# Loads of x, context and residual issued by GpSimd in a cross-attention kernel

## The chip, the core and the metric

The kernel runs on one core of one Trainium2 chip. Five engines work side by side, each through a queue of its own in program order: TensorE (matrix products into PSUM), VectorE, ScalarE, GpSimd and SyncE, which computes nothing and issues DMA transfers. Waits between engines go through semaphores. The metric is the device time of one execution in microseconds; lower is better.

## What is computed

For each of 32 batch elements, cross-attention with 20 heads of 16 channels from 256 positions of `x` to 116 text tokens, and a second, small attention to 4 image tokens whose scores are mixed with a cosine between the attended text and the image tokens. Cut to what matters:

```
q = heads(x @ W_q); k_t = heads(text @ W_k); v_t = heads(text @ W_v)       # x (32,256,320), text (32,116,512)
probs_t = softmax(q k_t^T * scale);  text_out = probs_t @ v_t
k_ip, v_ip = heads(ip @ W_k_ip), heads(ip @ W_v_ip)                        # ip: the last 4 tokens
sem = l2norm(probs_t @ text) . l2norm(ip)
probs_ip = softmax(q k_ip^T * scale + 0.5 * sem) * spatial_mask
out = (text_out + probs_ip @ v_ip) @ W_out + b_out + x
```

## The kernel before

Products are made in fp32 precision from two fp32r halves: each operand is split in a high and a low part (`xhi`, `xlo` of `x`; `chi`, `clo` of the context; `qhi`, `qlo`; `khi`, `klo`), and two or three products are added.

The kernel is written by hand, one queue per engine. The outer loop goes over passes `b` from -2 to 34, the inner one over ten steps `s`, one for each pair of heads ("unit"). In step `s` TensorE makes one piece of projection work for a neighbouring batch in the one shared PSUM bank `sharedP`, the scores of unit `s + 2`, the transposed scores of unit `s - 6` and the products with the values of unit `s - 7`. The pieces of a pass (line 62) are, in this order: the key rows of batch b+1, their transposes, OUT1 (the second half of the output projection) of b-3, Q01 (two thirds of the query projection) of b+2, PIP, TILE2 and TILES01 of b-2, VG (values and context products) of b+1, OUT0 of b-2, and Q2 (the rest of the query projection) of b+2.

TensorE needs the queries and keys stacked by pair of heads in `qs` and `ks`. SyncE copies them there, in four groups ("residues" 0 to 3, three copies each for the queries and three for the keys): `q_stack` waits for the low half of all queries (`q_low`, from GpSimd's `qlo`) and for the last use of the buffer (`st_mm`), `k_stack` for GpSimd's key blocks (`kd_ready`). The row maxima of the scores go the same way: VectorE finds them, TensorE transposes them, ScalarE puts them in `nmT` (line 663), and SyncE's `max_rows` (line 304) copies 20 rows of 1 KB into `qs`. The first transposed product of each half batch (line 508, units 0 and 5) waits for that copy.

GpSimd's pass is a fixed list: the rest of the low queries, the split of `x` for batch b+2 (`xhi` line 1032, `xlo` line 1034), the spread of the context blocks (1071), the key blocks for b+1 (1092, 1096 to 1103), `qlo` of Q01 (1082), `vbd` from the image values `viprep` (1111), the high part of the context of b+2 (1042), which waits for the VG product, its low part (1050), which waits for VectorE's `fsh` (905), the division `on_both` (1022) and the context's image columns and double (1059 to 1062). TensorE's piece Q01 of batch b+2 waits for `x_split`, which `xlo` raises.

The loads: `xT` (x transposed, 384 KB) and `cT` (context transposed, 240 KB) have two buffers each and are issued by `load_next`; `viprep` (the image values of a batch, repeated for the 20 heads, 200 KB) and `xn` (x for the residual, 320 KB) by `load_back`; the result leaves by `store` (320 KB). All of them stand in SyncE's queue between the query copies of residue 1 and of residue 2.

Of the kernel before, what the change touches and what calls it, by code (L numbers as in the profile page):

```python
# [36 lines left out]
P = 128  # L37
# [31 lines left out]
def cross_attention(nc, x, xt, ctxt, ipt, mask, wq, wk, wv, wki, wvi, wo,  # L69
# [7 lines left out]
    with ctx:  # L77
# [99 lines left out]
        c_in = [sem(f"c_in{i}") for i in range(2)]  # L177
        xn_in = [sem(f"xn_in{i}") for i in range(2)]
# [64 lines left out]

        def heads_of(t, u):

            pair = PAIR_AT[u]
            return t[:].rearrange("p (q h) z -> p q h z", q=QB)[:, :, 2 * pair:2 * pair + 2]
# [3 lines left out]
        def _(sp):  # L251
            def load_batch(b):
                sp.dma_start(xT[b % 2][:], xt[b]).then_inc(x_in[b % 2], 16)
                sp.dma_start(cT[b % 2][:], ctxt[b]).then_inc(c_in[b % 2], 16)

# [12 lines left out]

            def load_next(b):
                if not is_batch(b) or b < 2:  # L270
                    return
                sp.wait_ge(x_split, b - 1)
                sp.wait_ge(context_low, b - 1)
                load_batch(b)
# [32 lines left out]
            def load_back(b):  # L307
                if not is_batch(b):
                    return
                wait(sp, vbd_ready, b - 1)  # L310
                sp.dma_start(viprep[b % 2][:], vip_dram[b].unsqueeze(0).broadcast_to(
                    [H, N_IP, 2 * C])).then_inc(vip_in[b % 2], 16)
                if b >= 2:
                    sp.wait_ge(*free_of(OUT1, b - 2))
                sp.dma_start(xn[b % 2][:], x[b].rearrange("(q p) c -> p q c", p=P)).then_inc(
                    xn_in[b % 2], 16)
# [10 lines left out]
            for b in PASSES:  # L327
                if b == 0:
                    sp.wait_ge(vip_ready, 2)
                    sp.dma_start(vip_dram.rearrange("b n c -> (b n) c"),  # L330
                                 vip.rearrange("p l c -> p (l c)").bitcast(f32)).then_inc(vip_out, 16)
                    sp.wait_ge(vip_out, 16)
                q_stack(b + 1, 0)
                q_stack(b + 1, 1)
                if b == -1:
                    q_stack(b + 1, 2)
                    q_stack(b + 1, 3)
                    k_stack(b + 1, 0)
                    k_stack(b + 1, 1)
                    k_stack(b + 1, 2)  # L340
                    k_stack(b + 1, 3)
                    load_next(b + 3)
                    continue
                load_next(b + 3)
                store(b - 3)
                load_back(b - 1)
                q_stack(b + 1, 2)
                max_rows(b, 0)
                k_stack(b + 1, 0)
                k_stack(b + 1, 1)  # L350
                k_stack(b + 1, 2)
                q_stack(b + 1, 3)
                k_stack(b + 1, 3)
                max_rows(b, 1)
# [646 lines left out]
        def _(pool):  # L1001
# [24 lines left out]
            def split_x(b):  # L1026
# [3 lines left out]
                pool.wait_ge(x_in[b % 2], 16 * (b // 2 + 1))  # L1030
# [4 lines left out]

            def high_context(b):

                if not is_batch(b):
                    return
                pool.wait_ge(c_in[b % 2], 16 * (b // 2 + 1))  # L1040
                pool.wait_ge(*mm_of(VG, b - 1))
                g.tensor_copy(chi[:, :, 0:T], cT[b % 2][:, :, 0:T]).then_inc(c_high, 1)  # L1042
# [75 lines left out]
            for b in PASSES:  # L1118
# [10 lines left out]
                if b == -1:  # L1129
                    ip_context(0)  # L1130
                if b > -1:
# [9 lines left out]
                low_context(b + 2)  # L1141
                divide(b - 1)
                ip_context(b + 2)
# [44 lines left out]
```

## Time and profile before

| | us |
|---|---|
| median of 3 runs | 934.73 |
| lowest and highest | 933.69 and 938.44 |
| the profiled execution | 944.23 |
| its span, first to last instruction | 942.4 |

The profile is of one execution. It lists instructions with start and duration, the idle time before each and what ended it, and the clock that TensorE was granted as a share of 2.4 GHz. SPq is SyncE's queue: its durations are those of issuing, not of the transfer. PEld is TensorE's loading of weights, which overlaps its products. TensorE was granted 0.97 of full speed on average.

### The profile page before, as it was taken

The page shows a single profiled execution, that of the slowest core. Times are in us where ns is not written, and L with a number is a line of the kernel's source. Part 1 is how long each engine was busy: PE and PEld are TensorE (multiplying, and loading weights), DVE is VectorE, ACT ScalarE, POOL GpSimd, SP SyncE. Part 2 cuts the span into 40 slices and gives each one's busy share as a digit, 9 for nine tenths or more (in the row PEclk, how much of TensorE's full clock was granted, in tenths as well). Part 3 has the DMA queues.
Part 4 walks back from the last instruction along what each step waited for, and adds up shares of the span by engine and source line. Part 5 has one row for each costly group of instructions (what it writes and reads, how often), then busy time and mean ns, then how long its engine had stood idle before and what let it go on. Part 6 is the DMA issues. An engine that isn't in the chain of part 4 may idle for free.

```text
span 942.4 us, 24637 instructions
## 1 busy us (share of the span) xinstructions
PE 882.5 (94%) x6698; PEld 852.5 (90%) x6698; DVE 738.0 (78%) x3880; ACT 709.5 (75%) x2637; POOL 492.5 (52%) x578
## 2 busy tenths in 40 slices
PE   4679999989999999999999999999999999999995
PEld 4569999989999999989998999999999999999884
DVE  2747888878888788768887888888888888888883
ACT  3278887868887787778887888888878878888761
POOL 1644666535566555456654555666555556664110
PEclk9779999999999999999999999999999999999996
DMA  7435554435555444554543455554444555543310
GB/s 249 117 104 132 133 134 128 107 85 145 147 141 134 108 113 105 141 147 125 138 120 83 130 147 148 132 140 127 111 106 129 147 147 135 133 106 97 101 45 28
DMA packets 71256, 116.48 MB, mean 124 GB/s; under 512 B 15360, under 2 KB 45520, under 8 KB 71120
## 3 DMA queue, kind: packets, MB, share of 16 engines
q1 hardware_dynamic: 70592, 114.75, 46.6%
q8 instruction: 55, 0.90, 0.4%
q14 instruction: 81, 0.66, 0.2%
q10 hardware_dynamic: 528, 0.17, 0.1%
HBM read 41.79 MB, written 10.81 MB: 56 GB/s over the span
## 4 chain that ended last, share of the span: by engine, by line
PE 69%; DMA 8%; SPq 8%; DVE 6%; issue 4%; ACT 3%; POOL 2%; POOLq 0%; DVEq 0%; ACTq 0%
PE yP L522 23%; PE sharedP L391 14%; DMA qs<-nmT 8%; PE stP L508 7%; SPq L283 5%; PE scoresP L483 5%; PE sharedP L434 3%; PE sharedP L416 3%; PE sharedP L436 3%; PE sharedP L438 2%; PE sharedP L451 2%; PE sharedP L420 1%; PE sharedP L457 1%; ACT prob L654 1%; PE stP L495 1%
## 5 line engine op out<-in xcount | busy, mean ns | idle before, releaser
L522 PE MATMUL yP<-rhs,probT 116*128 116x138 f32 x2560 | 356.8, 282 | 0.0
L654 ACT ACTIVATE prob<-scoresP,nm 128x116 f32<-128x116 f32 x1280 | 351.9, 364 | 0.0
L522 PEld LDWEIGHTS yP<-rhs,probT 116*128 116x128 f32 x2560 | 326.9, 191 | 1.4
L839 DVE SCALAR_TENSOR_TENSOR yp<-yP,prob 128x116 f32<-128x116 f32 x1280 | 277.2, 271 | 30.7 <-PE yP L522 30.1
L806 DVE TENSOR_REDUCE nm<-scoresP 128x4 f32<-128x464 f32 x320 | 202.5, 633 | 64.9 <-PE scoresP L483 64.7
L670 ACT ACTIVATE probT<-stP 116x512 f32<-116x512 f32 x320 | 192.8, 603 | 23.6 <-PE stP L508 23.3
L508 PE MATMUL stP<-qs,ks 100*116 100x256 f32 x640 | 141.4, 302 | 19.7 <-DMA qs<-nmT 18.8
L483 PE MATMUL scoresP<-ks,qs 96*128 96x240 f32 x640 | 136.8, 296 | 8.1 <-ACT prob L654 8.1
L508 PEld LDWEIGHTS stP<-qs,ks 100*116 100x116 f32 x640 | 93.8, 181 | 30.1 <-DMA qs<-nmT 22.1
L1050 POOL TENSOR_TENSOR clo<-cT,cvhi 128x464 fp32r<-128x464 f32 x32 | 37.8, 1182 | 143.3 <-DVE fsh L905 133.2
L483 PEld LDWEIGHTS scoresP<-ks,qs 96*128 96x128 f32 x640 | 102.4, 193 | 11.0 <-ACT prob L654 7.0
L839 DVE DVE_READ_ACCUMULATOR yp<-yP,prob 128x1 f32 x1280 | 103.9, 81 | 0.0
L391 PE MATMUL sharedP<-xhi,Wqhi 128*128 128x256 f32 x288 | 87.8, 310 | 13.2 <-DVE xlo L864 9.2
L1042 POOL CAST cvhi<-cT 128x464 fp32r<-128x464 f32 x31 | 17.7, 572 | 147.9 <-PE sharedP L438 147.9
L391 PE MATMUL sharedP<-xlo,Wqhi 128*128 128x256 f32 x288 | 79.1, 289 | 0.0
L850 DVE COPY zlo<-yP 128x88 f32<-128x88 f32 x320 | 77.6, 242 | 1.0
L391 PEld LDWEIGHTS sharedP<-xhi,Wqhi 128*128 128x128 f32 x288 | 56.9, 198 | 13.8 <-issue 13.1
L1111 POOL TENSOR_TENSOR vbd<-viprep,ipmask 80x640 fp32r<-80x640 f32 x32 | 49.5, 1548 | 37.9 <-DMA viprep<-vip_scratch 21.4
L391 PE MATMUL sharedP<-Wohi,oThi 128*128 128x320 f32 x192 | 66.4, 346 | 3.1 <-DVE oTlo L940 1.9
L1082 POOL TENSOR_TENSOR qlo<-qlo,qhi 128x512 fp32r<-128x512 f32 x64 | 64.9, 1014 | 7.9 <-ACT qlo L606 6.0
L651 ACT COPY sip<-scoresP 128x16 f32<-128x16 f32 x320 | 55.8, 174 | 5.6 <-DVE nm L806 5.4
L1092 POOL TENSOR_TENSOR klo<-klo,khi 128x348 fp32r<-128x348 f32 x32 | 29.9, 934 | 57.0 <-DVE nm_parts L825 53.4
(135 smaller groups left out, 1815.4 us busy)
## 6 DMA issues: line engine op xcount, KB each, us to landing
xT<-in_xt SPq DMA_DIRECT2D x32, 384.0 KB, 3.6
qs<-qhi SPq DMA_DIRECT2D x128, 96.0 KB, 2.1
ks<-kdhi SPq DMA_DIRECT2D x128, 90.0 KB, 2.6
xn_both<-in_x SPq DMA_DIRECT2D x32, 320.0 KB, 5.9
out_y<-y_both SPq DMA_DIRECT2D x32, 320.0 KB, 4.1
qs<-qhi SPq DMA_DIRECT2D x128, 64.0 KB, 3.0
cT<-in_ctxt SPq DMA_DIRECT2D x32, 240.0 KB, 3.8
ks<-kdhi SPq DMA_DIRECT2D x128, 60.0 KB, 2.0
```

The source lines that it names most:

```text
L391: last = mm(dst, stationary, moving, start=n == 0, stop=n == len(operands) - 1)
L483: last = mm(scoresP[u % 2][:, 2 * T_ALL * q:2 * T_ALL * (q + 1)], qs[b % 2][0:NM_AT, u, q * P:(q + 1) * P], ks[b % 2][0:NM_AT, u, :], star ...
L508: last = mm(stP[0:T, h * S:(h + 1) * S], ks[b % 2][:, u, h * T_ALL:h * T_ALL + T], qs[b % 2][:, u, :], start=True, stop=True)
L522: last = mm(yP[u % 2][:, q, h * YW:(h + 1) * YW], probT[:, u % 2, h, q * P:(q + 1) * P], rhs[b % 2][:, PAIR_AT[u], h * ZW:h * ZW + YW], st ...
L651: copy(heads_of(sip[b % 3], u), sc[:, :, T:T_ALL].rearrange("p (q h) n -> p q h n", q=QB))
L654: last = nc.scalar.activation(prob[:, u, k, :], sc[:, k, 0:T], ACT.Exp, bias=nm[:, u // HALF, k // 2, k % 2, u % HALF:u % HALF + 1])
L670: nc.scalar.activation(probT[:, u % 2], stP[0:T, :].rearrange("t (h s) -> t h s", h=2), ACT.Exp).then_inc(probT_ready, 1)
L806: v.tensor_reduce(nm[:, u // HALF].rearrange("p q h j -> p (q h) j")[:, :, u % HALF], sc[:, :, 0:T], AX, ALU.max, negate=True).then_inc(ma ...
L839: last = v.scalar_tensor_tensor(yp[:, 2 * q + h, :], yP[u % 2][:, q, at:at + T], 1.0, prob[:, u, 2 * q + h, :], ALU.mult, ALU.mult, accum_ ...
L850: v.tensor_copy(heads_of(zlo[b % 2], u), z).then_inc(zlo_done, 1)
L1082: g.tensor_tensor(qlo[par][t], qlo[par][t].bitcast(f32), qhi[par][t].bitcast(f32), ALU.subtract).then_inc(q_low, 1)
L1111: g.tensor_tensor(vbd[b % 2][:], viprep[b % 2][:].rearrange("p (l c) -> p l c", l=2), ipmask[:].unsqueeze(1).broadcast_to([H * N_IP, 2, C] ...
```

## The change

Three loads leave SyncE's queue and are issued by GpSimd. `load_x(b + 4)` stands right behind the split of `x` for batch b+2, whose buffer it fills again; `load_context(b + 4)` behind the division, after the low part of the context of b+2 has been made; `load_residual(b - 1)` between the low part of the context and the division. In the first pass of GpSimd's loop the loads for batches 2 and 3 are issued together. The later loads have semaphores of their own, `x_next` and `c_next`; `arrival` chooses between them and those of the first two loads, which stay on SyncE. In SyncE's queue the load of the image values (now `load_values`) moves to the head of the pass, ahead of the query copies, and the store from behind the two removed loads to its place ahead of residue 2.

```diff
+        x_next = [sem(f"x_next{i}") for i in range(2)]
+        c_next = [sem(f"c_next{i}") for i in range(2)]
...
+        def arrival(b, first, later):
+
+            return (first[b], 16) if b < 2 else (later[b % 2], 16 * (b // 2))
...
-            def load_next(b):
-                if not is_batch(b) or b < 2:
-                    return
-                sp.wait_ge(x_split, b - 1)
-                sp.wait_ge(context_low, b - 1)
-                load_batch(b)
...
-            def load_back(b):
+            def load_values(b):
                 if not is_batch(b):
                     return
                 wait(sp, vbd_ready, b - 1)
                 sp.dma_start(viprep[b % 2][:], vip_dram[b].unsqueeze(0).broadcast_to(
                     [H, N_IP, 2 * C])).then_inc(vip_in[b % 2], 16)
-                if b >= 2:
-                    sp.wait_ge(*free_of(OUT1, b - 2))
-                sp.dma_start(xn[b % 2][:], x[b].rearrange("(q p) c -> p q c", p=P)).then_inc(
-                    xn_in[b % 2], 16)
...
+                load_values(b - 1)
                 q_stack(b + 1, 0)
                 q_stack(b + 1, 1)
...
-                load_next(b + 3)
                 store(b - 3)
-                load_back(b - 1)
                 q_stack(b + 1, 2)
...
-                pool.wait_ge(x_in[b % 2], 16 * (b // 2 + 1))
+                pool.wait_ge(*arrival(b, x_in, x_next))
...
+            def load_x(b):
+                if not is_batch(b) or b < 2:
+                    return
+                pool.wait_ge(x_split, b - 1)
+                g.dma_start(xT[b % 2][:], xt[b]).then_inc(x_next[b % 2], 16)
+
+            def load_context(b):
+                if not is_batch(b) or b < 2:
+                    return
+                pool.wait_ge(context_low, b - 1)
+                g.dma_start(cT[b % 2][:], ctxt[b]).then_inc(c_next[b % 2], 16)
+
+            def load_residual(b):
+                if not is_batch(b):
+                    return
+                if b >= 2:
+                    pool.wait_ge(*free_of(OUT1, b - 2))
+                g.dma_start(xn[b % 2][:], x[b].rearrange("(q p) c -> p q c", p=P)).then_inc(
+                    xn_in[b % 2], 16)
...
                 split_x(b + 2)
                 if b == -1:
                     ip_context(0)
+                if b == -1:
+                    load_x(2)
+                load_x(b + 4)
...
                 low_context(b + 2)
+                load_residual(b - 1)
                 divide(b - 1)
+                if b == -1:
+                    load_context(2)
+                load_context(b + 4)
                 ip_context(b + 2)
```

The order of the instructions at two places. First GpSimd, from the low part of the context (`clo`) at the end of one pass to the spread of the context blocks in the next. Before:

```order
L1050 TENSOR_TENSOR clo<-cT,cvhi 128x464 [waits c_high,fsh_done]
L1022 TENSOR_TENSOR on_both<-zlo,rl 128x640 [waits bank_mm,fsh_done,rl_done]
L1059 CAST cvhi<-ipnhi 128x4x4
L1060 CAST cvlo<-ipnlo 128x4x4
L1062 TENSOR_TENSOR cvlo<-clo 128x4x116 [waits context_low]
L1082 TENSOR_TENSOR qlo<-qlo,qhi 64x256 [waits bank_free]
L1032 CAST xhi<-xT 128x768 [waits bank_mm,x_in0,pip_done]
L1034 TENSOR_TENSOR xlo<-xT,xhi 128x768 [waits x_high]
L1071 COPY rhs<-rhs 116x9x120 [waits bank_free]
```

After, on the same engine:

```order
L1057 TENSOR_TENSOR clo<-cT,cvhi 128x464 [waits c_high,fsh_done]
L1040 DMA xn_both<-in_x 128x2x320 [waits bank_free]
L1009 TENSOR_TENSOR on_both<-zlo,rl 128x640 [waits bank_mm,fsh_done,rl_done]
L1033 DMA cT<-in_ctxt 128x480 [waits context_low]
L1066 CAST cvhi<-ipnhi 128x4x4
L1067 CAST cvlo<-ipnlo 128x4x4
L1069 TENSOR_TENSOR cvlo<-clo 128x4x116 [waits context_low]
L1089 TENSOR_TENSOR qlo<-qlo,qhi 64x256 [waits bank_free]
L1019 CAST xhi<-xT 128x768 [waits bank_mm,x_next1,pip_done]
L1021 TENSOR_TENSOR xlo<-xT,xhi 128x768 [waits x_high]
L1027 DMA xT<-in_xt 128x768 [waits x_split]
L1078 COPY rhs<-rhs 116x9x120 [waits bank_free]
```

Two DMA issues now stand between `clo` and `xlo`, and a third behind `xlo`.

Second SyncE, the stretch ahead of the transfer of the maxima of a first half (`qs<-nmT` in the last row); rows without waits belong to the query copies above them. Before, from the copies of residue 1 on:

```order
L283 DMA qs<-qhi 32x768 [waits st_mm,q_low]
L283 DMA qs<-qhi 32x768
L283 DMA qs<-qlo 32x768
L253 DMA xT<-in_xt 128x768 [waits context_low,x_split]
L254 DMA cT<-in_ctxt 128x480
L322 DMA out_y<-y_both 128x2x320 [waits bank_free]
L311 DMA viprep<-vip_scratch 80x1x640 [waits vbd_ready]
L315 DMA xn_both<-in_x 128x2x320 [waits bank_free]
L283 DMA qs<-qhi 32x512 [waits st_mm,q_low]
L283 DMA qs<-qhi 32x512
L283 DMA qs<-qlo 32x512
L304 DMA qs<-nmT 4x5x256 [waits nmT_ready]
```

After, on the same engine, from the maxima of the second half before to the copies of residue 2, behind which the maxima of the first half come:

```order
L299 DMA qs<-nmT 4x5x256 [waits nmT_ready]
L306 DMA viprep<-vip_scratch 80x1x640 [waits vbd_ready]
L278 DMA qs<-qhi 32x768 [waits st_mm,q_low]
L278 DMA qs<-qhi 32x768
L278 DMA qs<-qlo 32x768
L278 DMA qs<-qhi 32x768 [waits st_mm,q_low]
L278 DMA qs<-qhi 32x768
L278 DMA qs<-qlo 32x768
L313 DMA out_y<-y_both 128x2x320 [waits bank_free]
L278 DMA qs<-qhi 32x512 [waits st_mm,q_low]
L278 DMA qs<-qhi 32x512
L278 DMA qs<-qlo 32x512
```

Of the five transfers that stood ahead of the copies of residue 2, one is left; the image values stand ahead of all query copies.

## Rows read from the trace of the kernel before

**Rows 1.** First part of the page: busy us (share), instructions.

```profile
PE 882.5 (94%) x6698; PEld 852.5 (90%) x6698; DVE 738.0 (78%) x3880; ACT 709.5 (75%) x2637; POOL 492.5 (52%) x578
```

**Rows 2.** Waits: engine, line, releaser: us in total, times, longest.

```profile
POOL cvhi L1042 <- PE sharedP L438: 147.9, 31, 6.9
...
PE stP L508 <- DMA qs<-nmT: 18.8, 15, 3.3
```

**Rows 3.** Timeline, SyncE, maxima of second halves: start, us, instruction, [idle before].

```profile
94.25 0.68 SPq L304 DMA_DIRECT2D qs<-nmT  x1
...
454.29 0.68 SPq L304 DMA_DIRECT2D qs<-nmT  x1
...
480.71 0.68 SPq L304 DMA_DIRECT2D qs<-nmT  x1
...
858.77 0.68 SPq L304 DMA_DIRECT2D qs<-nmT  x1
```

**Rows 4.** Timeline of ScalarE, SyncE and TensorE around two stops.

```profile
409.94 0.36 ACT L663 CAST nmT<-stP 20x256 fp32r<-20x256 f32 x1
...
405.86 1.72 SPq L254 DMA_DIRECT2D cT<-in_ctxt  x1
...
411.45 0.69 SPq L304 DMA_DIRECT2D qs<-nmT  x1
...
416.75 0.50 PE L508 MATMUL stP<-qs,ks 100*116 100x256 f32 x2 [2.05 <-DMA qs<-nmT]
...
388.23 0.50 PE L508 MATMUL stP<-qs,ks 100*116 100x256 f32 x2 [1.14 <-DMA qs<-nmT]
```

**Rows 5.** Windows: length, busy us per engine, granted clock, DMA share, GB/s.

```profile
388.00:396.00 8.00, 7.77 (x57) 7.60 (x58) 5.73 (x30) 5.47 (x22) 0.57 (x1) 1.00 0.40 97
416.00:424.00 8.00, 7.25 (x40) 6.90 (x41) 3.48 (x19) 3.85 (x17) 0.57 (x1) 0.79 0.41 102
```

**Rows 6.** Timeline of GpSimd in an undisturbed pass, 453 to 470 us.

```profile
453.71 1.18 POOL L1050 TENSOR_TENSOR clo<-cT,cvhi 128x464 fp32r<-128x464 f32 x1 [4.60 <-DVE fsh L905]
...
457.28 0.73 POOL L1082 TENSOR_TENSOR qlo<-qlo,qhi 64x256 fp32r<-64x256 f32 x1
458.17 0.83 POOL L1032 CAST xhi<-xT 128x768 fp32r<-128x768 f32 x1 [0.16 <-DVE pip L920]
459.08 1.84 POOL L1034 TENSOR_TENSOR xlo<-xT,xhi 128x768 fp32r<-128x768 f32 x1
...
469.63 1.56 POOL L1111 TENSOR_TENSOR vbd<-viprep,ipmask 80x640 fp32r<-80x640 f32 x1 [0.95 <-DMA viprep<-vip_scratch]
```

**Rows 7.** Timeline: TensorE in that pass, then GpSimd and TensorE at the last split.

```profile
462.18 0.37 PE L391 MATMUL sharedP<-xhi,Wqhi 128*128 128x256 f32 x1
...
471.17 0.49 PE L508 MATMUL stP<-qs,ks 100*116 100x256 f32 x2
...
837.12 1.84 POOL L1034 TENSOR_TENSOR xlo<-xT,xhi 128x768 fp32r<-128x768 f32 x1
...
840.22 0.37 PE L391 MATMUL sharedP<-xhi,Wqhi 128*128 128x256 f32 x1
```

**Rows 8.** Timeline of SyncE's queue in the same undisturbed pass.

```profile
458.03 1.15 SPq L283 DMA_DIRECT2D qs<-qhi  x2
...
461.83 0.53 SPq L253 DMA_DIRECT2D xT<-in_xt  x1
462.40 0.45 SPq L254 DMA_DIRECT2D cT<-in_ctxt  x1
...
463.37 0.85 SPq L311 DMA_DIRECT2D viprep<-vip_scratch  x1
464.26 0.49 SPq L315 DMA_DIRECT2D xn_both<-in_x  x1
464.86 1.18 SPq L283 DMA_DIRECT2D qs<-qhi  x2
...
466.87 0.69 SPq L304 DMA_DIRECT2D qs<-nmT  x1
```

More of the change, by code:

```diff
@@ L251, in _ @@
         def _(sp):
-            def load_batch(b):
-                sp.dma_start(xT[b % 2][:], xt[b]).then_inc(x_in[b % 2], 16)
-                sp.dma_start(cT[b % 2][:], ctxt[b]).then_inc(c_in[b % 2], 16)
             def load_first():
@@ L332, in _ @@
                     sp.wait_ge(vip_out, 16)
+                if b == -1:
+                    for r in range(RES):
+                        q_stack(b + 1, r)
+                    for r in range(RES):
+                        k_stack(b + 1, r)
+                    continue
+                load_values(b - 1)
                 q_stack(b + 1, 0)
                 q_stack(b + 1, 1)
[L335 to L341, printed above, removed]
-                    load_next(b + 3)
-                    continue
-                load_next(b + 3)
                 store(b - 3)
-                load_back(b - 1)
                 q_stack(b + 1, 2)
@@ L1039, in high_context @@
                     return
-                pool.wait_ge(c_in[b % 2], 16 * (b // 2 + 1))
+                pool.wait_ge(*arrival(b, c_in, c_next))
                 pool.wait_ge(*mm_of(VG, b - 1))
@@ L1141, in _ @@
                 low_context(b + 2)
+                load_residual(b - 1)
                 divide(b - 1)
+                if b == -1:
+                    load_context(2)
+                load_context(b + 4)
                 ip_context(b + 2)
```

## Prediction

> **What bounds the kernel now.** I read the busy shares first: TensorE is busy for 94% of the span, GpSimd for 52% [rows 1]. So work taken off another engine is worth nothing by itself; only TensorE's idle time is. Next, the waits: in the steady loop TensorE stops mainly for one thing, the transfer of the row maxima `qs<-nmT`, 15 times for 18.8 us [rows 2]. Third, the issues of that transfer for the second half of a batch, one per batch, as a ruler: two neighbouring ones stand 480.71 - 454.29 = 26.42 us apart in a pass without a stop, and from 94.25 to 858.77 there are 28 passes in 764.52 us [rows 3]. 28 x 26.42 = 739.8, so 24.8 us of this execution are lost between these two marks.
>
> How one is lost is seen at 405 to 417 us [rows 4]. ScalarE finishes the maxima of the first half at 409.94 + 0.36 = 410.30. SyncE issues their transfer only at 411.45, since it is still working through its queue (one of the loads took 1.72 us there to issue). TensorE starts the product that needs it at 416.75, 2.05 us late. So the stop has two causes: the issue came 1.15 us late, and from issue to start 5.30 us went by, while the undisturbed pass has 471.17 - 466.87 = 4.30 us there [rows 7, 8]. Behind the stop the granted clock of 8 us is 0.79, a mixture of full (2.4 GHz) and half (1.2 GHz) speed; behind one of 1.14 us it stays at 1.00 [rows 4, 5]. So the 24.8 us are the stops themselves (18.8 less the one of pass 30) and the slow stretches behind the longest ones.
>
> **SyncE's queue.** Removed from it, between the end of the query copies of residues 0 and 1 and those of residue 2, are the issues of xT (0.53), cT (0.45) and the residual (0.49); that of the image values (0.85) goes ahead of the first query copies [rows 8], into the idle time before 458.03. The store stays, now in front of residue 2. From 461.83 to 464.86 there were 3.03 us of issues; now one store is left, about 0.5 us, so 2.5 us are free. Not all become slack, because the copies of residue 2 wait for `st_mm`. The product they wait for, unit 7 of the batch before, runs just ahead of 464.86 in the undisturbed pass; so I count no earlier start for them and none for the maxima behind. What is gained is room: an issue that takes 1.2 us too long ahead of them no longer delays them. And ahead of the maxima in the same queue stand 384 + 240 + 320 + 200 = 1144 KB less (sizes of the four transfers from their shapes), of which xT still moves at nearly the same time. I expect both causes to go.
>
> What is that worth? In the profiled execution at most the 24.8 us. Its time is 944.23 us (span 942.4 and 1.83 around it), the median of the runs shown 934.73, 9.5 less. TensorE has no gap in an undisturbed pass, so the missing 9.5 us, if not at the ends, are stops that the runs without a profile don't have: they then lose 24.8 - 9.5 = 15.3 us. The gain lies between 15.3 and 24.8; I take 17, near the lower end, as the profile's own traffic is the simplest reason for more stops.
>
> **GpSimd's queue.** Per pass it gets three issues. Between the wait for `fsh_done`, whose end is set by VectorE, and the end of `xlo`, it now does the context's low part (starts 453.71), the division, the small casts, `qlo` (457.28), then `xhi` (458.17, after 0.16 us of waiting) and `xlo`, which ends at 459.08 + 1.84 = 460.92 [rows 6]. Nothing else is idle in that chain. The residual's issue goes in behind the low part, the context's behind the division: both inside it. TensorE's product Q01 of the same batch starts at 462.18, 1.26 us after `xlo` [rows 7]. The last split gives 838.96 and 840.22, again 1.26, and so, to 0.03 us, do 26 of the 28 from batch 4 to batch 31; batch 4 has 0.70, one other 1.04. Both loads stand in the chain for 27 of them, for the last only the residual. So the chain can grow by 1.26 + 0.16 = 1.42 us before TensorE waits. Everything beyond is paid in full, as TensorE has no later gap to take it up: its whole sequence moves, and VectorE's `fsh` with it.
>
> Cost = 27 x (D - 1.42), D being the time of both issues on GpSimd.
>
> The trace has no transfer issued by GpSimd, so D is bounded. From below: 0.49 + 0.45 = 0.94, what SyncE needs for the same two [rows 8]; then it costs nothing. From above: twice the 1.56 us of the `vbd` product [rows 6], its slowest common elementwise instruction on a tile of that size, 3.12 in all: 27 x 1.70 = 45.9 us. Between ends that far apart I go by the row that is nearest in kind, the 0.85 us of SyncE's costliest load issue, plus a little because GpSimd builds in code what SyncE's queue has built for it: 0.95 each, D = 1.90. **27 x 0.48 = 13.0 us.**
>
> A page price stands apart: the Trainium skill ("DMA: Bandwidth & Descriptors", section Latency and other measured facts) gives about 1 us to the first byte on GpSimd's path and 0.6 on the others', calling the former the time of emission. If that were all GpSimd time, D would be 2.0 and the cost 15.7 us, an estimate from that page; no row here can show it.
>
> The third issue, xT, stands behind `xlo`, off that chain. It delays the key blocks. With all three in, the key copies start up to D/2 later than shifted by the stop, about 0.8 us; they are not urgent, since the first scores of the next batch stand near the end of TensorE's pass. By the `vbd` product at 469.63, before which GpSimd idles 0.95, and the longer idle time behind it (147.9 us in 31 waits for the context's product [rows 2]), the delay is absorbed. That product no longer waits for the image values. The query copies on SyncE start D = 1.9 us later, as they wait for `qlo`: 459.9 instead of 458.03, six issues in 3.8 us and the store bring SyncE to 464.2. Residue 2 may start at 464.86 plus the new stop of 0.48, 465.34. So 1.1 us of room is left for slow issues instead of 2.5, and it stays 1.1 for a larger D, since both sides then move alike. What covers the lost lead is the smaller backlog; without that cover, the maxima would be about as late as now.
>
> **Sum.** 934.73 - 17 + 13.0 = 930.7, say 931 us; the profiled execution by the same terms 944.23 - 24.8 + 13.0 = 932.4. A measurement of this kernel can tell about 0.5%, 4.7 us, from no change; this is inside.
>
> **Rivals.** *GpSimd issues cheaply* (D under 1.7): cost 27 x 0.28 = 7.6 at most, at the lower bound none: 934.73 - 17 = 917.7, with the larger gain 910. For it: the SyncE rows of 0.45 to 0.49. Against it: they are another path.
> *GpSimd becomes the bound* (slower): each issue costs over 1.1 us, D over 2.2. At 1.3 each the stop before Q01 is 1.18 us in every pass, 27 x 1.18 = 31.9, so 949.6 us; at 1.56 each 963.6. It decides for slower at D = 1.42 + 17/27 = 2.05. A single stop of 1.14 left the clock alone [rows 4, 5], so I add nothing for it; stops nearer to 2.05 would bring the slow clock on top. For it: nothing but 1.42 us shields TensorE, and elementwise instructions on such tiles take 1.2 to 1.8 us. Against it: issuing touches no data.
> *The maxima stay late.* A rule that speaks against the change: all issuing engines feed the same 16 DMA engines. In mechanism terms: xT, store and query copies still move at the same time as the maxima, only the 1.15 us of lateness of the stop of 2.05 goes, 56%. Gain 0.56 x 17 = 9.5, time 934.73 - 9.5 + 13.0 = 938.2. The Trainium skill states that rule ("DMA: Bandwidth & Descriptors", section "Issuing engines are not separate DMA queues"), adding that other issuers save only sequencer time. Against it here: cT, residual and image values now start some 10 us before the maxima and not in the 4.5 us in front of them.
>
> **Chances.** Forecast, D of 1.7 to 2.2: 0.40, its own range 925 to 939. Cheap issue: 0.20. GpSimd the bound: 0.31. Maxima still late: 0.09. By the 4.7 us: faster 0.20 + 0.19 of the forecast (D under 1.87) = 0.39; same 0.21 + 0.03 = 0.24; slower 0.31 + 0.06 = 0.37. The range goes from 915 (cheap, with a little more gain) to 955 (D of 2.8: 27 x 1.38 = 37.3 against 17), leaving out a bit under 0.2.
>
> **What would show it.** Right: no waits of TensorE for `qs<-nmT`, the maxima issued within 0.1 us of `nmT`; a new wait of Q01 for GpSimd's `xlo`, near 0.5 us, some 27 times, absent before; GpSimd's two issues of 0.95 us between `clo` and `xlo`; waits of `vbd` for the image values gone; undisturbed passes of 26.9 us. Wrong: a duration of an issue far from 0.95 (the whole result hangs on it, 27 us for each microsecond of D); waits for `qs<-nmT` that remain with a punctual issue; a wait of the scores for the key copies.

## The result, and the profile after

The changed kernel takes 925.95 us (median of 4 runs, 924.23 to 926.67) where the kernel before took 936.25 us beside it (933.69 to 938.44): 0.989 of the time, 95% interval 0.986 to 0.992. Its profiled execution took 924.23 us with a span of 922.4, that of before 944.23. So it is faster by about 1%, more than the 0.5% that a measurement of this kernel can tell, and 5 us below the 931 that were forecast.

First part of the page after (against [rows 1]), then rows of the waits.

```profile
PE 880.1 (95%) x6698; PEld 847.4 (92%) x6698; DVE 779.6 (85%) x3880; ACT 716.6 (78%) x2637; POOL 550.7 (60%) x670
```

```profile
POOL cvhi L1049 <- PE sharedP L425: 108.2, 31, 5.7
...
PE sharedP L378 <- POOL xlo L1021: 3.7, 1, 3.7
```

TensorE's waits for `qs<-nmT`, 18.8 us in [rows 2], have no row left. The new wait that was feared, Q01 for GpSimd's `xlo`, has one entry of 3.7 us in the first batches, and the kernel before has the same one. GpSimd's wait for the context's product fell by 39.7 us (147.9 to 108.2), which takes up part of the time of the issues, as forecast. One thing the forecast did not have: VectorE is busy 779.6 us instead of 738.0, with the same 3880 instructions.

The timeline of SyncE's queue after, second and first halves' maxima, the store and the copies of residue 2 (answers to [rows 3] and [rows 8]):

```profile
94.35 0.70 SPq L299 DMA_DIRECT2D qs<-nmT  x1
...
467.07 0.70 SPq L299 DMA_DIRECT2D qs<-nmT  x1
...
476.31 0.59 SPq L313 DMA_DIRECT2D out_y<-y_both  x1
477.76 1.14 SPq L278 DMA_DIRECT2D qs<-qhi  x2
...
479.77 0.70 SPq L299 DMA_DIRECT2D qs<-nmT  x1
...
493.61 0.68 SPq L299 DMA_DIRECT2D qs<-nmT  x1
...
839.23 0.69 SPq L299 DMA_DIRECT2D qs<-nmT  x1
```

The timelines of ScalarE and TensorE at the same maxima (compare [rows 4]):

```profile
479.39 0.36 ACT L650 CAST nmT<-stP 20x256 fp32r<-20x256 f32 x1
...
483.95 0.40 PE L495 MATMUL stP<-qs,ks 100*116 100x256 f32 x2
```

The maxima end at 479.75 and are issued at 479.77. The product that needs them starts at 483.95, without waiting. SyncE idles 0.86 us between the store and residue 2 (476.90 to 477.76). By the ruler of second halves a pass is 493.61 - 467.07 = 26.54 us, and the 28 passes are 839.23 - 94.35 = 744.88 us: 19.6 less than before, where 24.8 were lost to stops. So some 5 us were given back elsewhere; a pass took 26.42 to 26.45 when undisturbed and now usually takes 26.54 to 26.58.

GpSimd's timeline after, the chain of [rows 6], and then TensorE's Q01 (compare [rows 7]):

```profile
466.49 1.18 POOL L1057 TENSOR_TENSOR clo<-cT,cvhi 128x464 fp32r<-128x464 f32 x1 [4.61 <-DVE fsh L892]
467.61 0.75 POOL L1040 DMA_DIRECT2D xn_both<-in_x  x1
468.38 1.31 POOL L1009 TENSOR_TENSOR on_both<-zlo,rl 128x640 f32<-128x640 f32 x1
469.61 0.58 POOL L1033 DMA_DIRECT2D cT<-in_ctxt  x1
...
470.54 0.95 POOL L1069 TENSOR_TENSOR cvlo<-clo 128x464 fp32r<-128x464 f32 x1
...
473.03 1.85 POOL L1021 TENSOR_TENSOR xlo<-xT,xhi 128x768 fp32r<-128x768 f32 x1
475.17 0.56 POOL L1027 DMA_DIRECT2D xT<-in_xt  x1 [0.30 <-POOL xlo L1021]
475.73 1.25 POOL L1078 COPY rhs<-rhs 116x1080 f32<-116x1080 f32 x2
```

```profile
475.08 0.37 PE L378 MATMUL sharedP<-xhi,Wqhi 128*128 128x256 f32 x1
```

The two issues take 0.75 + 0.58 = 1.33 us, where 1.90 were forecast and 1.42 were free. `xlo` ends at 474.88, 0.20 us before Q01; it was 1.26. In 26 passes this room is 0.20 to 0.24 us, so the chain just fits.

Where VectorE's 41.6 us are, the grouped instructions show, of before and then of after (busy us, mean ns, idle before):

```profile
L920 DVE SCALAR_TENSOR_TENSOR pip<-fexp,smask,frec 128x80 f32<-128x80 f32 x64 | 39.2, 650 | 1.1
...
L819 DVE CAST nm_parts<-nm 128x20 fp32r<-128x20 f32 x64 | 12.2, 190 | 2.2
```

```profile
L907 DVE SCALAR_TENSOR_TENSOR pip<-fexp,smask,frec 128x80 f32<-128x80 f32 x64 | 60.2, 979 | 1.1
...
L806 DVE CAST nm_parts<-nm 128x20 fp32r<-128x20 f32 x64 | 39.1, 611 | 2.2
```

Two small instructions, unchanged in the code, last 330 and 421 ns longer on average. The timelines say beside what, before (one row of GpSimd, two of VectorE) and after (VectorE; GpSimd's rows are above):

```profile
456.36 0.96 POOL L1062 TENSOR_TENSOR cvlo<-clo 128x464 fp32r<-128x464 f32 x1
...
456.83 1.27 DVE L920 SCALAR_TENSOR_TENSOR pip<-fexp,smask,frec 128x80 f32<-128x80 f32 x2
...
462.29 0.18 DVE L819 CAST nm_parts<-nm 128x20 fp32r<-128x20 f32 x1
```

```profile
469.61 1.99 DVE L907 SCALAR_TENSOR_TENSOR pip<-fexp,smask,frec 128x80 f32<-128x80 f32 x2
...
475.57 1.31 DVE L806 CAST nm_parts<-nm 128x20 fp32r<-128x20 f32 x1
```

`pip` is two instructions. Before, the first (0.59 us) starts within `cvlo` and ends 0.10 us behind it, at 457.42; the second (0.76 us) runs beside the short `qlo` (457.28, [rows 6]) and ends 0.10 us behind that. After, the first takes 0.77 us beside the issue of the context and the small casts, and the second 1.29 us: it starts ahead of `cvlo` and runs until 471.60, 0.11 us past its end (470.54 + 0.95 = 471.49). At the end of the trace of before, where GpSimd is idle, an instruction of `pip` takes 0.29 to 0.30 us. So `pip` was lengthened in the kernel before already, and the shift of GpSimd's chain puts it beside more. The cast, 0.18 us long when undisturbed, now starts within GpSimd's issue of xT (475.17 to 475.73) and lasts until 476.88, 0.10 us short of the end of the copies of `rhs` (476.98).

What `pip` costs TensorE is seen between its products with the values around that step, before and then after:

```profile
458.74 1.10 PE L522 MATMUL yP<-rhs,probT 116*128 116x138 f32 x8
...
461.32 1.10 PE L522 MATMUL yP<-rhs,probT 116*128 116x138 f32 x8
```

```profile
471.51 1.10 PE L509 MATMUL yP<-rhs,probT 116*128 116x138 f32 x8
...
474.23 1.10 PE L509 MATMUL yP<-rhs,probT 116*128 116x138 f32 x8
```

2.58 us became 2.72: the row maxima behind `pip` come later on VectorE, ScalarE's exponentials 0.15 us later, and TensorE's next product 0.14 us later. 28 such passes make 3.9 of the 5.2 us between the two accounts (24.8 and 19.6). Most of the rest is one early pass, below.

### The profile page after: what moved, and what is told of

Same layout as the page of the kernel before. It is cut to its first block, busy times and chain, and to the rows that moved or that the text cites. A ratio compares the mean times of both kernels' runs of the same rounds, so it can differ in the third digit from the quotient of the medians.

```text
span 922.4 us, 24607 instructions
## 1 busy us (share of the span) xinstructions
PE 880.1 (95%) x6698; PEld 847.4 (92%) x6698; DVE 779.6 (85%) x3880; ACT 716.6 (78%) x2637; POOL 550.7 (60%) x670
## 4 chain that ended last, share of the span: by engine, by line
PE 91%; DVE 4%; ACT 3%; issue 1%; DMA 0%; DVEq 0%; ACTq 0%
PE yP L509 31%; PE sharedP L378 18%; PE stP L495 9%; PE scoresP L470 8%; PE sharedP L438 4%; PE sharedP L403 4%; PE sharedP L421 4%; PE sharedP L423 3%; PE sharedP L444 2%; PE sharedP L425 2%; PE sharedP L407 2%; PE stP L482 2%; ACT prob L641 1%; PE sharedP L413 1%; PE sharedP L430 1%
## 5 line engine op out<-in xcount | busy, mean ns | idle before, releaser
L657 ACT ACTIVATE probT<-stP 116x512 f32<-116x512 f32 x320 | 195.3, 610 | 16.0 <-PE stP L495 15.9
L1049 POOL CAST cvhi<-cT 128x464 fp32r<-128x464 f32 x31 | 17.7, 572 | 108.2 <-PE sharedP L425 108.2
L907 DVE SCALAR_TENSOR_TENSOR pip<-fexp,smask,frec 128x80 f32<-128x80 f32 x64 | 60.2, 979 | 1.1
L1021 POOL TENSOR_TENSOR xlo<-xT,xhi 128x768 fp32r<-128x768 f32 x31 | 57.9, 1869 | 2.5
```

The lines of the kernel that those rows point to most:

```text
L657: nc.scalar.activation(probT[:, u % 2], stP[0:T, :].rearrange("t (h s) -> t h s", h=2), ACT.Exp).then_inc(probT_ready, 1)
L907: last = v.scalar_tensor_tensor(pip[b % 2][:, q].rearrange("p (h n) -> p h n", n=N_IP), fexp[:, heads], smask[:, q:q + 1], frec[:, heads]. ...
L1021: g.tensor_tensor(xlo[:], xT[b % 2][:], xhi[:].bitcast(f32), ALU.subtract).then_inc(x_split, 1)
```

## The experiments

The theory after the trace: the stops at the maxima went because there is less ahead of them in the queue and on the DMA engines; GpSimd's issues are too short to stop Q01; `pip`, beside GpSimd's shifted `cvlo`, costs 0.14 us a pass. The rivals: the gain needs GpSimd as issuer; the loss is the issues themselves, or the lengthened cast; lateness or backlog alone is the cause of the stops. Times are medians of four runs (ten of two_issues, two of late_issue); the ratio is to runs of the kernel before on the same chip. The pass is the usual one, the median of the 28 of the ruler in the profiled execution.

| kernel | us | ratio, 95% interval | pass, us | `pip`, ns | cast, ns |
|---|---|---|---|---|---|
| queue_only | 919.09 | 0.976 (0.969 to 0.982) | 26.45 | 650 | 190 |
| sync_head | 919.2 | 0.976 (0.969 to 0.982) | 26.45 | 653 | 190 |
| gpsimd_only | 923.98 | 0.981 (0.973 to 0.989) | 26.56 | 981 | 611 |
| small_loads | 918.21 | 0.975 (0.968 to 0.981) | 26.45 | 651 | 193 |
| values_small | 918.81 | 0.977 (0.972 to 0.982) | 26.45 | 650 | 193 |
| x_late | 926.83 | 0.986 (0.980 to 0.991) | 26.56 | 981 | 273 |
| behind_split | 918.22 | 0.976 (0.971 to 0.982) | 26.45 | 648 | 765 |
| two_issues | 943.3 | 1.007 (1.003 to 1.010) | 27.32 | 744 | 392 |
| late_issue | 1018.43 | 1.080 (1.072 to 1.087) | 28.2 to 31.0 | 651 | 193 |
| whole_again | 925.12 | 0.981 (0.978 to 0.984) | 26.58 | 982 | 613 |
| behind_again | 918.51 | 0.973 (0.970 to 0.977) | 26.43 | 648 | 773 |

The kernels small_loads and values_small leave out bytes that they would need: their later batches are computed from stale data, and they serve for their time alone.

### Parts of the change alone

**queue_only**: the kernel before, the image values alone moved to the head of the pass.

```diff
+                load_values(b - 1)
                 q_stack(b + 1, 0)
```

> Only SyncE's queue is reordered: the image values go to the head of the pass, x, context and residual stay on SyncE at their old place, nothing is issued by GpSimd. Theory (the gain is the end of the stops at the maxima, which come from late issue and from the 1144 KB queued ahead of them together; GpSimd's new issues cost 0.13 us a pass through VectorE): 0.9 us of issuing and 200 KB are gone from in front of the maxima, so over half of the stops go, passes without a stop stay at 26.42 us, time 926 to 931 us. Rival A (late issue alone makes the stops): nearly all stops go, 920 to 924 us. Rival B (queued bytes alone make them): 200 of 1144 KB go, 932 to 936 us.

919.09 us, 7 us below the theory's 926 to 931 and better than the whole change. The theory was wrong in that over half of the stops would go: its trace has no wait for `qs<-nmT` at all, though x, context, store and residual still stand ahead of residue 2 and the maxima are issued up to 0.78 us late (1.51 once, in batch 30). The time is nearest to that of rival A, but late issues without a stop speak against its reason. The gain at the maxima needs no work on GpSimd.

**gpsimd_only**: the three loads on GpSimd, the image values at their old place.

```diff
                 store(b - 3)
+                load_values(b - 1)
                 q_stack(b + 1, 2)
```

> Only the three loads go to GpSimd; the image values stay between the query copies of residues 1 and 2. Theory: 1.6 us of issuing and 560 KB leave the stretch in front of the maxima (x still moves there, in another ring), no stops are left or one or two short ones, passes of 26.55 us, time 925 to 928 us, like the whole change. Rival (the move of the image values is what pays): stops remain, passes of 26.55 us, time 932 us or more.

923.98 us, within 2 us of the whole change and 1 us under the range expected; no stop at the maxima, and `pip` at 981 ns. Either half of the change ends the stops; the half on GpSimd brings the longer pass.

**sync_head**: all four loads on SyncE at the head of the pass, the residual one batch earlier.

```diff
+                load_values(b - 1)
+                load_residual(b - 2)
+                if b > -1:
+                    load_next(b + 3)
                 q_stack(b + 1, 0)
...
-                load_next(b + 3)
                 store(b - 3)
-                load_back(b - 1)
```

> All four loads (values, residual, x, context) stay on SyncE but stand at the head of the pass, in front of the query copies of residue 0, in SyncE's idle time; the residual is that of one batch earlier. GpSimd issues nothing. Theory: no stops at the maxima, and passes back at 26.42 us instead of 26.57, as VectorE's two-input instructions meet GpSimd's at the old moments: 921 to 923.5 us, below both kernels. Rival (the 0.15 us a pass come from the loads' transfers at that time, not from GpSimd's shifted instructions): passes of 26.55 us, 925 to 927 us. Rival (the loads at the head hold up the query copies): new stops, above 926 us.

919.2 us, 2 us under the range expected: the maxima are issued 0.02 to 0.03 us behind `nmT` in every pass but that of batch 30 (up to 0.61), and that punctuality brings nothing over queue_only. Passes of 26.45 us also answer the rival of the transfers: x, context and residual moved at another time without GpSimd do not lengthen the pass. What helps is that the stops are gone, by whichever way.

### Lateness or backlog

**small_loads**: in the kernel before, x, context and residual bring 128 bytes per partition from batch 2 on; 896 of the 944 KB are not moved, and the issues stay where they are.

```diff
-                sp.dma_start(xT[b % 2][:], xt[b]).then_inc(x_in[b % 2], 16)
-                sp.dma_start(cT[b % 2][:], ctxt[b]).then_inc(c_in[b % 2], 16)
+                sp.dma_start(xT[b % 2][:, 0, 0:32], xt[b][:, 0, 0:32]).then_inc(x_in[b % 2], 16)
+                sp.dma_start(cT[b % 2][:, 0, 0:32], ctxt[b][:, 0, 0:32]).then_inc(c_in[b % 2], 16)
...
+                    sp.dma_start(xn[b % 2][:, 0, 0:32], x[b][0:P, 0:32]).then_inc(xn_in[b % 2], 16)
+                    return
```

> The kernel before with every issue in its old place, but from batch 2 on x, context and residual bring only 128 bytes per partition each, so that 896 KB less stand ahead of the maxima; results of later batches are then of stale data. Theory (backlog and lateness together): the maxima land about 2 to 3 us after issue, which covers a late issue of 1.2 us, so no stops or nearly none, 920 to 924 us, although the issue is still late by 0.1 to 1.2 us in some passes. Rival A (late issue alone): the stops stay, at 930 us or more.

**values_small**: the same with the image values alone, 128 bytes per row.

```diff
+                n = 2 * C if b < 2 else 32
+                sp.dma_start(viprep[b % 2][:, 0:n], vip_dram[b, :, 0:n].unsqueeze(0).broadcast_to(
+                    [H, N_IP, n])).then_inc(vip_in[b % 2], 16)
```

> The kernel before with every issue in its old place; only the image values, from batch 2 on, bring 128 bytes per row instead of 2560, so their 200 KB are gone while their 0.85 us of issuing and the 944 KB of the other loads stay in front of the maxima (later batches then use stale values). Theory after the first four runs (a stop needs lateness and backlog together, and the image values' bytes are a large part of what delays the maxima): few or no stops, 918 to 924 us, although issues come up to 1.2 us late as before. Rival (in the run with only the queue reordered it was the 0.9 us of earlier issue that ended the stops): the stops stay, 933 us or more.

Both have the time of queue_only, 918.21 and 918.81 us. Timelines of ScalarE, SyncE and TensorE in small_loads:

```profile
688.31 0.36 ACT L665 CAST nmT<-stP 20x256 fp32r<-20x256 f32 x1
...
689.89 0.70 SPq L304 DMA_DIRECT2D qs<-nmT  x1
...
692.90 0.40 PE L510 MATMUL stP<-qs,ks 100*116 100x256 f32 x2
```

The issue is 1.22 us late, later than the 1.15 of the stop of 2.05 us in [rows 4], and TensorE does not wait: 3.01 us later its product starts on time. So an issue late by up to 1.2 us makes no stop by itself, when less is queued ahead of it. The reverse stands in the trace of before, timelines of the same three engines at 133 to 139 us:

```profile
133.11 0.36 ACT L663 CAST nmT<-stP 20x256 fp32r<-20x256 f32 x1
...
133.50 0.69 SPq L304 DMA_DIRECT2D qs<-nmT  x1
...
138.77 0.49 PE L508 MATMUL stP<-qs,ks 100*116 100x256 f32 x2 [0.91 <-DMA qs<-nmT]
```

Issued 0.03 us late, it took 5.27 us to the product, and TensorE stopped 0.91 us. In the 15 stops of before the issue was 0.03 to 2.46 us late and the time from issue to product 3.51 to 6.31; the two together exceed 4.23, the time from the end of `nmT` to the product in an undisturbed pass, by the length of the stop and 0.14 to 0.21 us more.

Which of the four transfers matter is not settled further: without the 200 KB of the image values 944 KB stay, and with them the copy is on time (one stop of 0.16 us is left). Whether it is the bytes, or that the values go to 80 partitions with rows of 2560 bytes, was not tried.

**late_issue**: sync_head with the query copies of residue 2 in nine pieces instead of three. Lateness is added where there is little backlog.

```diff
+                    elif r == 2:
+                        for u, c0, c1 in ((0, 0, S), (1, 0, S // 2), (1, S // 2, S)):
+                            sp.dma_start(stack[QUAD * i:QUAD * (i + 1), FIRST[r] + u, c0:c1].bitcast(f32),
+                                         src[:, u, c0:c1].bitcast(f32)).then_inc(s, 16)
+                        continue
```

> All loads on SyncE at the head of the pass, as in sync_head, but the query copies of residue 2 are issued in nine pieces of the same total size in place of three, so that SyncE reaches the maxima of each first half some 3.5 us after ScalarE finished them (six more issues of about 0.58 us), while hardly anything is queued on the DMA engines ahead of them. In values_small and small_loads a transfer issued late landed some 2.5 us after its issue when little was ahead of it, and the undisturbed pass has 4.23 us from the end of nmT to the product that needs them. Theory (the stop is lateness plus landing minus what TensorE has left): 3.5 + 2.5 - 4.2 = 1.8 us of stop in each of some 30 passes, waits of TensorE for qs<-nmT of 50 to 60 us in all, and a time of 919 + 54 = 973 us, up to 1010 if the granted clock falls behind each stop as it did behind the stop of 2.05 us in the kernel before. Rival (without a backlog lateness alone makes no stop): 919 to 925 us and no waits for qs<-nmT.

A row of its waits, the timelines of the three engines at one stop, and the window behind that stop (length, busy us per engine, granted clock, DMA share, GB/s):

```profile
PE stP L519 <- DMA qs<-nmT: 66.3, 30, 2.9
```

```profile
468.43 0.36 ACT L674 CAST nmT<-stP 20x256 fp32r<-20x256 f32 x1
...
473.06 0.71 SPq L309 DMA_DIRECT2D qs<-nmT  x1
...
475.58 0.50 PE L519 MATMUL stP<-qs,ks 100*116 100x256 f32 x2 [2.40 <-DMA qs<-nmT]
```

```profile
475.58:484.00 8.42, 8.42 (x49) 8.07 (x50) 3.92 (x25) 4.42 (x19) 0.57 (x1) 0.80 0.48 117
```

Lateness 4.27, landing 2.52, stop 2.40 (4.27 + 2.52 - 4.23 = 2.56). All 30 stops have lateness of 3.62 to 4.77 and 2.48 to 2.83 from issue to product. The mechanism held; the size missed, since lateness was up to 1.3 us above the 3.5 assumed: 66 us of stops instead of 54. The time is 99 us above sync_head, so 33 us more than the stops, and 8 us above the upper end expected. They are the clock: behind 23 of the 30 stops the next 8 us have a granted clock of 0.79 or less, a mixture of 2.4 and 1.2 GHz. By the ruler, a pass with a stop of 1.77 us takes 28.2 us where the clock behind it stays at 1.00, which is 26.45 and the stop, and 29.8 us where it is 0.79, 1.6 us more.

### What the later pass comes from

**x_late**: the whole change, the load of x issued behind the key blocks instead of right behind `xlo`.

```diff
                 split_x(b + 2)
-                load_x(b + 4)
...
+                if b > -1:
+                    load_x(b + 4)
```

> The whole change, but x is loaded behind the key blocks instead of behind xlo, so the spread of the context blocks starts 0.85 us earlier. Theory (pip sets the longer pass, the blocked nm_parts cast is absorbed): the cast's mean falls clearly below 0.61 us, pip stays at 0.98, passes stay at 26.57, 923 to 926 us. Rival (the blocked cast sets it): passes back to 26.44, 919 to 921 us.

**behind_split**: the whole change, all three issues right behind `xlo`, so that none stands between `clo` and `xlo`.

```diff
                 load_x(b + 4)
+                if b > -1:
+                    load_context(b + 3)
+                load_residual(b - 2)
...
                 low_context(b + 2)
-                load_residual(b - 1)
                 divide(b - 1)
-                load_context(b + 4)
```

> The whole change, but GpSimd issues all three loads right behind xlo, where only that of x stood; the chain from the context's low part to xlo is then as in the kernel before. Theory (passes grew from 26.43 to 26.57 us because the division, casts and the context's double moved against VectorE's pip instructions, which wait for GpSimd's instruction in flight): pip back at 0.65 us mean, passes 26.43 to 26.46, no stops, 918.5 to 921 us. The cast nm_parts then meets the issues themselves: if an issue blocks VectorE, its mean is over 0.4 us, if only GpSimd's tensor instructions do, it is back near 0.2. Rival (issuing from GpSimd costs the pass by itself, wherever): 26.55 us and 924 us.

The grouped instructions of VectorE, x_late and then behind_split:

```profile
L907 DVE SCALAR_TENSOR_TENSOR pip<-fexp,smask,frec 128x80 f32<-128x80 f32 x64 | 60.3, 981 | 1.1
...
L806 DVE CAST nm_parts<-nm 128x20 fp32r<-128x20 f32 x64 | 17.5, 273 | 2.2
```

```profile
L806 DVE CAST nm_parts<-nm 128x20 fp32r<-128x20 f32 x64 | 49.0, 765 | 2.2
L907 DVE SCALAR_TENSOR_TENSOR pip<-fexp,smask,frec 128x80 f32<-128x80 f32 x64 | 39.0, 648 | 1.1
```

The two cross over, and the pass follows `pip`: with a short cast and a long `pip` it is 26.56 us, with a long cast and a short `pip` 26.45. The cast is absorbed. (The time of x_late, 926.83, has something else in it: its profiled execution has two stops at the maxima in the first batches, of 2.64 and 0.38 us.) Timelines of GpSimd and VectorE in behind_split show the cast at its longest:

```profile
472.65 0.71 POOL L1040 DMA_DIRECT2D xn_both<-in_x  x1
473.35 1.25 POOL L1078 COPY rhs<-rhs 116x1080 f32<-116x1080 f32 x2
...
472.62 1.88 DVE L806 CAST nm_parts<-nm 128x20 fp32r<-128x20 f32 x1
```

It starts with the residual's issue and ends at 474.50, 0.10 us before the copies do (474.60), though alone it takes 0.18 us. The mean of 765 ns is above the 0.4 us set beforehand: instructions that only issue a transfer lengthen the cast too.

The Trainium skill ("SBUF — State Buffer", section Who interferes with whom) says that VectorE and GpSimd share one pair of ports to SBUF as an exclusive lock: a VectorE instruction with two inputs in SBUF contends with a GpSimd instruction that reads SBUF, as does a two-port cast, and the second to start is blocked. `pip`, with `fexp` and `frec` in SBUF, ending 0.11 us behind `cvlo`, agrees; that the lock is the cause was not tested apart from position. What behind_split shows is that the place of the issues makes the difference; it takes away both the shift of `cvlo` and the issues beside `pip`, and so does not tell the two apart.

**two_issues**: the whole change with the residual and the context in two halves each, four issues between `clo` and `xlo`.

```diff
-                g.dma_start(cT[b % 2][:], ctxt[b]).then_inc(c_next[b % 2], 16)
+                for k in range(2):
+                    g.dma_start(cT[b % 2][:, 2 * k:2 * k + 2], ctxt[b][:, 2 * k:2 * k + 2]).then_inc(c_next[b % 2], 16)
...
+                for q in range(2):
+                    g.dma_start(xn[b % 2][:, q], x[b][q * P:(q + 1) * P]).then_inc(xn_in[b % 2], 16)
```

> The whole change with the residual and the context loaded in two halves each, four issues between clo and xlo instead of two. Theory of the prediction (the chain can grow by 1.42 us, beyond that each pass pays in full): four issues of about 0.56 us make D = 2.24 to 2.4 instead of 1.34, TensorE waits for xlo 0.7 to 0.9 us in each of 27 passes, 19 to 24 us slower than the whole change, 943 to 949 us. Rival (TensorE finds the time elsewhere, as fsh comes earlier): 924 to 930 us. If an issue costs by its descriptors, the halves take 0.38 and 0.29 us, D stays at 1.34 and so does the time.

A row of its waits, and the timelines of GpSimd and VectorE:

```profile
PE sharedP L378 <- POOL xlo L1021: 17.3, 27, 1.0
```

```profile
478.19 1.11 POOL L1042 DMA_DIRECT2D xn_both<-in_x  x2
...
480.54 1.11 POOL L1034 DMA_DIRECT2D cT<-in_ctxt  x2
...
480.18 1.47 DVE L907 SCALAR_TENSOR_TENSOR pip<-fexp,smask,frec 128x80 f32<-128x80 f32 x2
```

D is 2.22 us here, and the wait appears that the prediction named: Q01 for `xlo`, 27 times. 27 x (2.22 - 1.42) gives 21.6 us; the waits are 17.3, and the time is 943.3 against 925 to 926, 17 to 18 us more. But `pip` is shorter here than in the changed kernel, 744 ns. Against the kernels that have neither stops nor a longer `pip` (918 to 919) the difference is 24 to 25 us, and by the ruler a pass takes 0.87 us more, where the law gives 0.80. So the law stands, to some 4 us on either side. Against the latter it is a little too cheap, and the trace shows a reason: even when it waits, Q01 starts 0.15 us behind `xlo`, so that of the 1.26 us only 1.11 could be used. Four issues of half the bytes take 0.56 us each, the same as the whole context (0.58): the price is per issue, not per byte.

The row of `pip` bears on what lengthens it. Its second instruction takes 1.00 us, from 480.64 to 481.64, and all that time GpSimd does nothing but issue the context (480.54 to 481.65), while `cvlo` is still to come. So an issue beside it lengthens `pip` as well, and not only `cvlo`: of the 0.14 us a pass, how much is the shift and how much the issue of the context is not separated.

### The changed kernel and behind_split on one chip

**whole_again** and **behind_again** repeat the changed kernel and behind_split, without an edit.

> The changed kernel once more, on the same chip as behind_again, so that the two stand against one set of runs of the kernel before. Theory: 926 us, passes of 26.56 us with pip at 980 ns.

> The whole change with GpSimd's three issues right behind the split of x, once more, on the same chip as whole_again. Theory (the collision of pip with GpSimd's moved work costs 0.13 us in each pass and more): 918 us, passes of 26.45 us, 6 to 9 us under whole_again. Rival (the difference between the earlier sets of runs was the chip's): within 2 us of whole_again.

925.12 (923.79 to 926.41) against 918.51 us (917.11 to 918.7): 6.6 us, and the ranges do not meet, so it was not the chip's. In the profiled executions 27 passes of 0.15 us make 4.1 of the 6.0 us between the rulers. The rest is the first full pass. VectorE and TensorE there, in whole_again and then in behind_again:

```profile
97.46 2.06 DVE L907 SCALAR_TENSOR_TENSOR pip<-fexp,smask,frec 128x80 f32<-128x80 f32 x2
...
101.34 0.56 PE L470 MATMUL scoresP<-ks,qs 96*128 96x240 f32 x2 [1.58 <-ACT prob L641]
```

```profile
97.69 1.35 DVE L907 SCALAR_TENSOR_TENSOR pip<-fexp,smask,frec 128x80 f32<-128x80 f32 x2
...
100.85 0.49 PE L470 MATMUL scoresP<-ks,qs 96*128 96x240 f32 x2 [0.87 <-ACT prob L641]
```

The same stop is 0.71 us longer, and so is `pip` (2.06 against 1.35): the row maxima behind `pip` and ScalarE's exponentials, for which TensorE waits there, start 0.48 and 0.49 us later there. So `pip` costs more in this pass than in a later one. In whole_again the granted clock from 102 to 106 us was 0.62. That pass took 28.60 us, in behind_again 26.64; in the first profile of the changed kernel, with a stop of the same 1.58 us and the clock at 1.00, 27.35.

## Why the prediction was right and where it was wrong

**The bound and the stops: right.** The waits for the maxima were what could be gained, and both causes went. In the profiled execution they were worth the whole 24.8 us: queue_only, with the image values alone moved, took 918.85 us under the profile, and 944.23 - 24.8 = 919.4. One of the two causes was weighed wrongly: lateness of 1.2 us makes no stop where less is queued ahead, a landing of 5.3 us makes one without it. So the two halves of the change were not both needed.

**The gain of 17 us: near enough, at the low end.** The kernels without stops and without the longer pass lie at 918.2 to 919.2 us. 934.73 - 17 was 917.7. But the kernel before itself has medians of 936.25 to 944.36 in the four sets of runs, and against those the stops are worth 17 to 26 us. Its stops come and go from run to run (929.92 to 949.66 us over all); the kernels without them repeat within 1 to 3 us. The reason given for the low end, the profile's own traffic, is not borne out: the profiled executions of the kernels without stops lie at most 0.9 us above their medians. That 17 and not 25 fitted the 934.73 was in part luck, as that median lies low among the kernel's own.

**GpSimd's term of 13.0 us: wrong, by the size of D.** The step that failed is "0.95 each, D = 1.90". Measured are 0.75 for the residual (256 rows of 1280 bytes) and 0.58 for the context, 1.33 together, below the 1.42 that were free; the cost is 0 instead of 13.0. No pass waits; 0.22 us are left between `xlo` and Q01, of which 0.15 cannot be used (two_issues), so that it just fits. I had gone by SyncE's dearest load issue and added to it, where its issues of the same two loads, 0.49 and 0.45, were nearer. The room of 1.42 us and the law 27 x (D - 1.42) were tested by two_issues and held to 4 us. In the cost this was the rival of the cheap issue, though its time of 917.7 was not reached, for the reason below.

The price on the page of the Trainium skill that was quoted ("DMA: Bandwidth & Descriptors", section Latency and other measured facts), about 1 us on GpSimd's path, would have given D = 2.0. As time that GpSimd is busy, the rows of 0.56 to 0.75 us do not agree with it.

**The term that was missing.** Nothing in the working priced what else GpSimd's shifted instructions meet. The two issues and the shift of the chain behind them put `pip` beside the context's issue and the whole of `cvlo`: some 0.14 us in each pass, and a longer stop in the first, 6.6 us in all on one chip. That the place of the issues does it is shown by behind_split; through which instruction is in part argued. That is why the kernel lies at 925 to 926 and not at 918 to 919. That the forecast of 931 was off by only 5 is luck: an overpriced term of 13 stood in for one of 7 that was not seen.

**SyncE's queue and the room: right in kind.** Residue 2 starts at 477.76, 0.86 us after the store, where 1.1 were expected. The maxima are issued up to 0.20 us late in three passes, elsewhere within 0.03. The third issue is absorbed, as forecast: GpSimd's wait for the context's product shrinks from 147.9 to 108.2 us. The key copies on SyncE now wait for the key blocks, 28 times, and TensorE does not notice.

**"Maxima stay late": refuted.** The load of x is still issued 4.6 us ahead of the maxima (475.17 and 479.77; before it was 5.0), so it did not get out of their way; what did are the context and the residual, issued 10 and 12 us ahead (469.61, 467.61), and the image values. From `nmT` to the product it is at most 4.24 us in every pass. **"GpSimd becomes the bound": refuted for this change, real one step further.** It is two_issues, 1.007 of the time before.

## What to carry to other kernels

Before work goes to another engine to clear a queue, see whether moving one transfer within the queue does the same: here one moved load, on the engine where it was, gave 919.1 us where the whole change gave 925 to 926. Price an added instruction by two things, its own time against the room of its chain, and what the instructions behind it will then run beside: on GpSimd, an issue and the shift that it brings lengthened VectorE's work, though VectorE had no more to do. If an issue must go on GpSimd, put it where the engine has slack behind it: behind_split, the same three loads right behind `xlo`, takes 918.2 to 918.5 us, level with queue_only and sync_head (919.1 and 919.2).

## What the runs showed of the hardware that was not expected

- An issue on GpSimd mostly takes 0.54 to 0.58 us for 128 rows of 960 to 3072 bytes (single ones of xT up to 0.72), and 0.71 to 0.76 us for 256 rows of 1280 bytes; split in halves, a load takes 1.11 us of GpSimd. An issue that waits for the instruction just ahead of it starts 0.30 us after that one's end (475.17 after `xlo`).
- VectorE's cast of 128x20, 0.18 us undisturbed, lasts 1.31 us beside GpSimd's issue of xT and the copy behind it, and 1.88 us where the issue of the residual comes first. An instruction of `pip` takes 0.29 to 0.30 us where GpSimd is idle, 1.00 us beside nothing but the issues of the context (two_issues) and 1.29 us beside `cvlo`; on average `pip` goes from 650 to 980 ns.
- A copy of the maxima lands early enough for a product 2.5 us after its issue when little is ahead of it (late_issue), and up to 6.3 us with the old backlog.
- In the kernel before the granted clock was 0.79 over the 8 us behind each of the four stops of 1.84 us and more, and 1.00 behind the eleven of 1.53 us or less. In late_issue stops of 1.77 us were followed by either, and one of 2.46 by 1.00: the length of a stop alone does not decide it.
